# State space layer: the last column of each state kept by ScalarE, the residual added by TensorE in PSUM and copied out by ScalarE

## The chip, the cores and the metric

The kernel runs on one core of a Trainium2 chip. The metric is the device time of one execution in microseconds. Its engines work on queues of their own and meet at semaphores: TensorE (PE in the profile), VectorE (DVE), ScalarE (ACT), GpSimd (POOL) and SyncE (SP), whose queue here issues the DMAs.

## What is computed

An image of 2 x 256 channels x 4096 positions goes through a group norm, a state space layer, attention with eight heads and a mixture of eight experts. The change touches the state space layer alone. Cut to what matters:

```python
def step(h, inp):
    dt_t, b_t, c_t, x_t = inp
    dA = jnp.exp(dt_t[:, :, None] * A)
    h = dA * h + dt_t[:, :, None] * b_t[:, None, :] * x_t[:, :, None]
    y = jnp.einsum('bdn,bn->bd', h, c_t)
    return (h, y)
_, ys = jax.lax.scan(step, h0, seq)
y = ys.transpose(1, 0, 2) + xin * D_skip
y = y * silu(z)
out = y @ W_out
...
x = x + _L0_conv_ref(_gn(x), ...)
```

There are 512 inner channels and 16 states for each. All is in 32-bit floats.

## The kernel before

`state_space_layer` cuts the 2 x 4096 positions into 16 chunks of 512 (T). The 512 inner channels are four tiles m of 128 partitions. A chunk c runs 16 steps, one for each state n, and in the gaps of these steps it prepares chunk c+1 (norm, input product, convolution, dt, B and C). The loop `pairs` holds two chunks. The order on each engine is written out by hand; every engine has a `chunk` function with the loop over n.

One step n, over the engines:
- ScalarE, `decay(c, j, n)`: four Exp (one for each m) into `dec[:, n % 2]`. Two buffers, so it waits until the scans of state n-2 are done (`states_ready`). Behind each decay stands `prepare(n, ...)`, the work for chunk c+1.
- VectorE, `scan_step`: for each half (two m) two drives `psd = dtx * B` (L491) and two scans (L502) that make the state `st[:, n % 4, m]` over the 512 positions. Between the first two drives and the first two scans stands `keep_last` of the state before, n-1 (L480): it copies the last column of `st` for all four m, times `keep` (0 where a new image begins, else 1), into `last[:, n-1]`, where the scan of the next chunk begins.
- GpSimd: multiplies the state by C in place, in two halves of 128x1024 (L579). It waits for `last_kept`, as it overwrites the column, and for the drives (`drive_ready`) of the same half of the next step, which VectorE issues behind the scans.
- TensorE, `sum_states`: adds the products into `psy` in PSUM by an ident product (L669), two steps later.
- SyncE: loads the rows of B and C three steps ahead (`load_bc`), when GpSimd has freed a buffer.

Once a chunk there are: `gate` (VectorE, step 2, `psy * silu(z)`, L469), `out_product` (TensorE, step 2, L655), `residual` (VectorE, step 4: `xr + psp`, two additions, L475), the store of `xr` (SyncE, step 6), `times_rstd` (GpSimd, step 2, two products of 128x512 between the multiplies of states 1 and 2, L566), `gain` (ScalarE, step 3, waits for times_rstd, L331), `copy_xz` (ScalarE, steps 5, 6, 9, 14, L341), `copy_conv` (steps 7 and 8, L347), `silu_conv` (step 9, a Silu between two table loads, L352), `dt_and_dtx` (VectorE, step 14, L459 and L463) and `subtract_mean` (VectorE, step 15, L447).

Of the kernel before, what the change touches and what calls it, by code (L numbers as in the profile page):

```python
# [7 lines left out]
ALU = mybir.AluOpType  # L8
# [33 lines left out]
def ds1(i):  # L42
    return bass.ds(i, 1)
# [94 lines left out]
def state_space_layer(nc, sems, ctx, x, w, scale_of, shift_of, bc_rows, x1):  # L138
# [18 lines left out]
    neg_a = sb("neg_a", [P, MT, NS])  # L157
    keep = sb("keep", [P, NCH + 1])
    epsc = sb("eps", [P, 2])

    ln_g = cols[:, 0:KT]
    ln_b = cols[:, KT:2 * KT]
# [63 lines left out]
    drive_ready = sem("drive_ready")  # L226
    states_ready = sem("states_ready")
    last_kept = sem("last_kept")
    hc_ready = sem("hc_ready")
    slot_free = sem("slot_free")  # L230
    y_gated = sem("y_gated")
# [18 lines left out]
    with nc.Block() as block:  # L250
# [55 lines left out]
        def _(act):  # L306
# [48 lines left out]
            def silu_z(cn, jn):  # L355
                act.wait_ge(xz_copied, 2 * MT * (cn + 1))
                s.activation(sz[jn][:], sz[jn][:], ACT.Silu).then_inc(sz_ready, 1)
                s.preload_act_table_set("natural_log_exp_and_others")

            def keep_rows(cn):  # L360
                G = 2 * NS
                act.wait_ge(bc_ready, cn + 1)
                act.wait_ge(bc_stored, 16 * cn)
                s.activation(bcs[:], psp[0:G, 0], ACT.Copy).then_inc(bc_kept, 1)
                s.activation(dlow[:], psp[G:G + DTR, 0], ACT.Copy).then_inc(dlow_copied, 1)
# [12 lines left out]
            def log_part(cn):  # L378
                act.wait_ge(sp_ready, 2 * cn + 1)
                s.activation(cv[:], cv[:], ACT.Ln, bias=epsc[:, 1:2]).then_inc(sp_ready, 1)  # L380

            def decay(c, j, n):
                if n == 0:
                    act.wait_ge(dt_ready, c + 1)
                act.wait_ge(states_ready, MT * (NS * c + n + 1))
                for m in range(MT):
                    s.activation(dec[:, n % 2, m], dt[j][:, m], ACT.Exp, scale=neg_a[:, m, n:n + 1]).then_inc(dec_ready, 1)  # L387

# [43 lines left out]
            def chunk(c, j):  # L432
                for n in range(NS):
                    decay(c, j, n)
                    prepare(n, c + 1, 1 - j)

            pairs(act, chunk)

        @block.vector
        def _(dve):  # L440
            v = nc.vector

            def subtract_mean(cn):
                dve.wait_ge(mean_ready, cn + 1)
                dve.wait_ge(xz_ready, 2 * MT * cn)
                for k in range(KT):
                    v.tensor_tensor(dn[:, k], xh[:, k], psp[:, 0], ALU.subtract).then_inc(d_ready, 1)  # L447

            def keep_tail(cn):

                dve.wait_ge(conv_ready, MT * cn)
                v.tensor_scalar(xi[:, :, 0:TAPS - 1], xi[:, :, T:T + TAPS - 1], keep[:, ds1(cn)], None,
                                ALU.mult).then_inc(tail_kept, 1)

            def dt_and_dtx(cn, jn):
                dve.wait_ge(u_copied, MT * (cn + 1))
                dve.wait_ge(sp_ready, 2 * cn + 2)

                v.scalar_tensor_tensor(out=dt[jn][:], in0=dt[jn][:], scalar=0.0, in1=cv[:], op0=ALU.max,  # L459
                                       op1=ALU.add).then_inc(dt_ready, 1)  # L460
                dve.wait_ge(dt_ready, cn + 1)
                dve.wait_ge(xc_ready, cn + 1)
                v.tensor_tensor(dtx[jn][:], dt[jn][:], xc[jn][:], ALU.mult).then_inc(dtx_ready, 1)  # L463

            def gate(c, jp):

                dve.wait_ge(slot_free, NS * c + SLOTS)
                dve.wait_ge(sz_ready, c)
                v.tensor_tensor(xc[jp][:], psy[:], sz[jp][:], ALU.mult).then_inc(y_gated, 1)  # L469

            def residual(c):
                dve.wait_ge(xr_loaded, 16 * (c + 1))
                for k in range(KT):
                    dve.wait_ge(out_ready, KT * c + k + 1)
                    v.tensor_tensor(xr[:, k], xr[:, k], psp[:, k], ALU.add).then_inc(x1_ready, 1)  # L475

            def keep_last(c, n):

                dve.wait_ge(states_ready, MT * (NS * c + n + 1 + 2))
                v.tensor_scalar(last[:, n].unsqueeze(2), st[:, n % SLOTS, :, T - 1:T], keep[:, ds1(c + 1)], None,  # L480
                                ALU.mult).then_inc(last_kept, 1)

            def scan_step(c, j, n):
                if n == 0:
                    dve.wait_ge(dtx_ready, c + 1)
                dve.wait_ge(bc_loaded[n % BC_SLOTS], 16 * (NS // BC_SLOTS * c + n // BC_SLOTS + 1))
                for half in range(2):
                    ms = range(half * MT // 2, (half + 1) * MT // 2)
                    for m in ms:
                        dve.wait_ge(states_ready, MT * (NS * c + n + 2) + m - 1)  # L490
                        v.tensor_tensor(psd[:, m % 2], dtx[j][:, m], bcb[:, n % BC_SLOTS, 0], ALU.mult).then_inc(drive_ready, 1)  # L491
                    if half == 0:
                        if n == 0:
                            keep_last(c - 1, NS - 1)
                        else:
                            keep_last(c, n - 1)
                        dve.wait_ge(slot_free, NS * c + n + 1)
                        dve.wait_ge(last_kept, NS * c + n + 1)
                    for m in ms:
                        dve.wait_ge(drive_ready, MT * (NS * c + n) + m + 1)  # L500
                        dve.wait_ge(dec_ready, MT * (NS * c + n) + m + 1)
                        v.tensor_tensor_scan(st[:, n % SLOTS, m], dec[:, n % 2, m], psd[:, m % 2], last[:, n, m:m + 1],  # L502
                                             ALU.mult, ALU.add).then_inc(states_ready, 1)

            v.memset(keep[:], 1.0).then_inc(set_up, 1)
            v.memset(epsc[:, 0:1], LN_EPS)
            v.memset(epsc[:, 1:2], 1.0).then_inc(set_up, 1)
            dve.wait_ge(set_up, 1)
            for b in range(B + 1):
                v.memset(keep[:, b * CPB:b * CPB + 1], 0.0)  # L510
            v.memset(xi[:], 0.0).then_inc(set_up, 1)
            v.memset(last[:], 0.0).then_inc(last_kept, NS - 1)

            v.memset(psy[:], 0.0).then_inc(slot_free, SLOTS - LAG)
            v.memset(st[:], 0.0).then_inc(hc_ready, 2 * LAG)
            v.memset(sz[1][:], 0.0).then_inc(states_ready, 2 * MT)
            v.memset(xc[1][:], 0.0)
            v.memset(cv[:], 0.0).then_inc(set_up, 1)
            dve.wait_ge(w_loaded, 16 * len(WLOADS))  # L520
            dve.wait_ge(set_up, 4)
            for m in range(MT):
                for k in range(TAPS):
                    v.tensor_scalar(tap_diag[:, m, k], ident[:], taps[:, m, k:k + 1], None, ALU.mult).then_inc(diag_ready, 1)
                v.tensor_scalar(skip_diag[:, m], ident[:], d_skip[:, m:m + 1], None, ALU.mult).then_inc(diag_ready, 1)

            def prepare(n, cn, jn):
                if n == 2:
                    keep_tail(cn)
                if n == 14:  # L530
                    dt_and_dtx(cn, jn)

            def before_scan(n, cn, jn):
                if n == 15:
                    subtract_mean(cn + 1)

            subtract_mean(0)
            for n in range(NS):
                before_scan(n, 0, 0)
                prepare(n, 0, 0)  # L540

            def chunk(c, j):
                for n in range(NS):
                    if n == 2:
                        gate(c, 1 - j)
                    if n == 4:
                        residual(c)
                    before_scan(n, c + 1, 1 - j)
                    scan_step(c, j, n)
                    prepare(n, c + 1, 1 - j)  # L550

            pairs(dve, chunk)
            keep_last(NCH - 1, NS - 1)
            v.memset(epsc[:, 0:1], LN_EPS).then_inc(drive_ready, MT)
            gate(NCH, 1)
            residual(NCH)

        @block.gpsimd
        def _(pool):
# [25 lines left out]
        def _(pe):  # L585
# [61 lines left out]
            def out_product(c, jp, at_end=False):  # L647
                pe.wait_ge(y_gated, c + 1)

                pe.wait_ge(d_ready, KT * (c + 2))  # L650
                if not at_end:
                    pe.wait_ge(ln_ready, c + 2)
                for k in range(KT):
                    for m in range(MT):
                        ins = t.matmul(psp[:, k], w_out[:, m, k * P:(k + 1) * P], xc[jp][:, m],  # L655
                                       start=(m == 0), stop=(m == MT - 1))
                    ins.then_inc(out_ready, 1)

            def sum_states(c, i, j):

# [1358 lines left out]
```

## Time and profile before

| | us |
|---|---|
| median of 3 runs | 7310.07 (7303.1 to 7311.94) |
| profiled execution | 7309.93 |
| its span | 7307.7 |
| VectorE busy over the span | 5750.8 |
| TensorE busy over the span | 6696.4 |
| the layer's 16 chunks, first scan step to last keep_last | 132.8 to 2216.0 |

### The profile page before, as it was taken

How to read it: one execution, taken by the hardware profiler on the slowest of the kernel's cores; microseconds unless marked ns; L12 is line 12 of the kernel's file. 1: busy time of each engine (PE TensorE's matmuls, PEld its weight loads, DVE VectorE, ACT ScalarE, POOL GpSimd, SP SyncE). 2: the span in 40 equal slices, each digit the busy share in tenths (PEclk: the TensorE clock that was granted, in tenths of full speed). 3: DMA queues.
4: the chain of work that ended last, by engine and by line, in shares of the span. 5: the costliest groups of instructions: out<-in, count | busy, mean ns of one | idle time of the engine just before them, and what ended most of it. 6: DMA issues, size and time to landing. Idle time of an engine off the chain costs nothing. (4 is left out here: it accounts for less than half of the span.)

```text
span 7307.7 us, 187918 instructions
## 1 busy us (share of the span) xinstructions
PE 6696.4 (92%) x70098; PEld 3621.6 (50%) x70098; DVE 5750.8 (79%) x8087; ACT 4048.8 (55%) x4504; POOL 3633.9 (50%) x1970
## 2 busy tenths in 40 slices
PE   5889888888888989999999999999999978999999
PEld 2333333333333446666665666666666653434443
DVE  5999999999994488888888888888888874444444
ACT  3555555555553436666666667676666653333333
POOL 1656566565660037677676767677776750000000
PEclk9989999899998979999999999999999988999999
DMA  2222222222224620101001010100001021211111
GB/s 89 82 75 78 76 77 82 75 77 76 78 81 134 189 63 11 38 11 32 17 17 31 9 40 9 40 9 24 24 16 33 11 73 59 78 52 58 73 52 67
DMA packets 186936, 403.95 MB, mean 55 GB/s; under 512 B 29827, under 2 KB 101855, under 8 KB 183530
## 3 DMA queue, kind: packets, MB, share of 16 engines
q1 hardware_dynamic: 186090, 392.56, 16.8%
q8 instruction: 545, 8.93, 0.5%
q14 instruction: 301, 2.47, 0.1%
HBM read 314.24 MB, written 78.21 MB: 54 GB/s over the span
## 5 line engine op out<-in xcount | busy, mean ns | idle before, releaser
L1244 DVE TENSOR_REDUCE at_mx<-at_ps_m 128x1 f32<-128x512 f32 x4184 | 2783.4, 690 | 520.3 <-PE at_ps_m L1335 436.8
L1234 ACT ACTIVATE at_ex<-at_ps_s,score_scale 128x1024 f32<-128x1024 f32 x2048 | 2276.2, 1114 | 1123.5 <-PE at_ps_s L1361 839.6
L1207 POOL TENSOR_TENSOR at_es<-at_ex 128x1024 f32<-128x1024 f32 x960 | 2280.7, 2378 | 935.8 <-ACT at_ex L1234 934.6
L1335 PE MATMUL at_ps_m<-at_k_max,at_q 96*32 96x512 f16 x16736 | 1803.8, 387 | 27.3 <-DVE at_identm L1271 17.3
L579 POOL TENSOR_TENSOR l_st<-l_st,l_bcb 128x1024 f32<-128x1024 f32 x512 | 1203.8, 2351 | 882.3 <-DVE l_last L480 565.5
L1361 PE MATMUL at_ps_s<-at_q,at_k_main 99*32 99x512 f16 x16392 | 1355.3, 382 | 23.7 <-issue 23.7
L1377 PE MATMUL at_ps_o<-at_ex,at_v 128*32 128x256 f32 x16384 | 1321.1, 381 | 13.5 <-issue 13.1
L502 DVE TENSOR_TENSOR_SCAN l_st<-l_dec,l_last,l_psd 128x512 f32<-128x512 f32 x1024 | 1248.7, 1258 | 1.9 <-ACT l_dec L387 1.7
L669 PE MATMUL l_psy<-l_st,l_ident 128*128 128x512 f32 x2064 | 1007.8, 637 | 227.5 <-POOL l_st L579 226.2
L669 PEld LDWEIGHTS l_psy<-l_st,l_ident 128*128 128x128 f32 x2064 | 409.7, 203 | 806.3 <-issue 490.1
L1335 PEld LDWEIGHTS at_ps_m<-at_k_max,at_q 96*32 96x32 f16 x16736 | 592.9, 96 | 372.2 <-DVE at_mx L1244 65.1
L387 ACT ACTIVATE l_dec<-l_dt,l_neg_a 128x512 f32<-128x512 f32 x1024 | 651.9, 713 | 195.1 <-DVE l_st L502 195.1
L1361 PEld LDWEIGHTS at_ps_s<-at_q,at_k_main 99*32 99x32 f16 x16392 | 586.4, 97 | 327.9 <-issue 50.9
L1377 PEld LDWEIGHTS at_ps_o<-at_ex,at_v 128*32 128x32 f32 x16384 | 587.1, 110 | 298.3 <-ACT at_ex L1234 144.9
L491 DVE TENSOR_TENSOR l_psd<-l_dtx,l_bcb 128x512 f32<-128x512 f32 x1024 | 710.8, 737 | 6.9 <-DVE l_st L502 4.7
L1387 PE MATMUL at_ps_o<-at_es,at_ones 128*32 128x256 f32 x7680 | 619.5, 379 | 0.0
L1801 PE MATMUL ex_psh<-ex_xn,ex_w 128*128 128x512 f32 x1032 | 510.2, 641 | 0.0
L1814 PE MATMUL ex_psy<-ex_hg,ex_w 128*128 128x512 f32 x1024 | 466.3, 598 | 36.4 <-DVE ex_hg L1672 36.4
L1387 PEld LDWEIGHTS at_ps_o<-at_es,at_ones 128*32 128x32 f32 x7680 | 288.8, 111 | 124.8 <-POOL at_es L1207 5.1
L1814 PEld LDWEIGHTS ex_psy<-ex_hg,ex_w 128*128 128x128 f32 x1024 | 191.8, 190 | 296.4 <-issue 234.8
L1801 PEld LDWEIGHTS ex_psh<-ex_xn,ex_w 128*128 128x128 f32 x1032 | 206.1, 205 | 259.0 <-issue 258.6
L1620 ACT ACTIVATE ex_hg<-ex_psh,ex_b 128x512 f32<-128x512 f32 x256 | 166.0, 683 | 248.7 <-PE ex_psh L1801 247.8
(222 smaller groups left out, 5021.9 us busy)
## 6 DMA issues: line engine op xcount, KB each, us to landing
l_bcb<-bc_rows SPq DMA_DIRECT2D x259, 512.0 KB, 3.7
ex_gb<-gates SPq DMA_DIRECT2D x17, 2048.0 KB, 7.0
at_v<-v_rows SPq DMA_DIRECT2D x36, 512.0 KB, 4.4
v_rows<-qkv_vt SPq DMA_DIRECT2D x64, 256.0 KB, 2.9
at_k_max<-k_parts SPq DMA_DIRECT2D x108, 128.0 KB, 2.7
at_k_main<-k_parts SPq DMA_DIRECT2D x108, 128.0 KB, 2.7
at_q<-q_parts SPq DMA_DIRECT2D x198, 64.0 KB, 2.0
l_xb<-in_x SPq DMA_DIRECT2D x18, 512.0 KB, 4.8
```

What stands on the lines that cost most here:

```text
L491: v.tensor_tensor(psd[:, m % 2], dtx[j][:, m], bcb[:, n % BC_SLOTS, 0], ALU.mult).then_inc(drive_ready, 1)
L502: v.tensor_tensor_scan(st[:, n % SLOTS, m], dec[:, n % 2, m], psd[:, m % 2], last[:, n, m:m + 1], ALU.mult, ALU.add).then_inc(states_ready, 1)
L579: g.tensor_tensor(part, part, bcb[:, n % BC_SLOTS, 1].unsqueeze(1).to_broadcast([P, MT // 2, T]), ALU.mult).then_inc(hc_ready, 1)
L669: ins = t.matmul(psy[:, m], ident[:], st[:, n % SLOTS, m], start=False, stop=(n == NS - 1), skip_group_check=True)
L1207: g.tensor_tensor(es[:, i % ES], ex[:, e], ex[:, e + 1], ALU.add).then_inc(es_ready, 1)
L1234: nc.scalar.activation(ex[:, k % EX], ps_s[:, k % 2], ACT.Exp, scale=scale_col).then_inc(ex_ready, 1)
L1244: v.tensor_reduce(mx[:, par, u // (2 * QT), u % (2 * QT):u % (2 * QT) + 1], ps_m[:, slot % BANKS], AX.X, ALU.max)\
L1335: ins = t.matmul(ps_m[rows, slot % BANKS], q_st[c % QB][0:3 * HD, s, q * P + rows.start:q * P + rows.stop], k_max[:, s, kc * T:(kc + 1) * ...
L1361: ins = t.matmul(ps_s[rows, k % 2, s], k_main[:, s, k * P + rows.start:k * P + rows.stop], q_st[c % QB][:, s], start=True, stop=True)
L1377: ins = t.matmul(ps_o[rows, 0:QH], v_sb[:, k, s * 2 * HD:s * 2 * HD + HD], ex[:, k % EX, s, qh * QH:(qh + 1) * QH], start=(k == 0), stop=( ...
L1387: ins = t.matmul(ps_o[rows, QH:T], ones[:], es[:, i % ES, s, qh * QH:(qh + 1) * QH], start=False, stop=False, skip_group_check=True)
L1801: ins = t.matmul(psh[:, e % 2, m], w1[:, e, k, m * P:(m + 1) * P], xn[j][:, k], start=(k == 0), stop=(k == KT - 1))
```

## The change

Four things are edited. `keep_last` goes from VectorE to ScalarE: there `decay(n)` begins with keep_last of state n-2 (for n = 0 and 1 of states 14 and 15 of the chunk before), on the wait that decay had; the factor comes from a new two-column tile `kept`, written once a chunk at step 1. `residual` leaves VectorE: TensorE adds `xr` to the sum in PSUM by an ident product behind the four products of `out_product`, and ScalarE copies the result over `xr` at step 4, behind decay(4) and ahead of prepare(4). TensorE waits for `xr_loaded` before the first of these. `last_kept` starts at NS - LAG = 14.

```diff
             def decay(c, j, n):
                 if n == 0:
                     act.wait_ge(dt_ready, c + 1)
-                act.wait_ge(states_ready, MT * (NS * c + n + 1))
+                if n < LAG:
+                    keep_last(c - 1, 1 - j, NS + n - LAG)
+                else:
+                    keep_last(c, j, n - LAG)
...
+            def residual(c):
+                for k in range(KT):
+                    act.wait_ge(out_ready, KT * c + k + 1)
+                    s.activation(xr[:, k], psp[:, k], ACT.Copy).then_inc(x1_ready, 1)
...
+            def keep_last(c, j, n):
+
+                act.wait_ge(kept_ready, c + 2)
+                act.wait_ge(states_ready, MT * (NS * c + n + 1 + 2))
+                s.activation(last[:, n].unsqueeze(2), st[:, n % SLOTS, :, T - 1:T], ACT.Identity, scale=kept[:, j:j + 1])\
+                    .then_inc(last_kept, 1)
...
             def chunk(c, j):
                 for n in range(NS):
                     decay(c, j, n)
+                    if n == LAG - 1:
+                        s.activation(kept[:, j:j + 1], keep[:, ds1(c + 1)], ACT.Copy).then_inc(kept_ready, 1)
+                    if n == 4:
+                        residual(c)
                     prepare(n, c + 1, 1 - j)
...
-            def residual(c):
-                dve.wait_ge(xr_loaded, 16 * (c + 1))
-                for k in range(KT):
-                    dve.wait_ge(out_ready, KT * c + k + 1)
-                    v.tensor_tensor(xr[:, k], xr[:, k], psp[:, k], ALU.add).then_inc(x1_ready, 1)
-
-            def keep_last(c, n):
-
-                dve.wait_ge(states_ready, MT * (NS * c + n + 1 + 2))
-                v.tensor_scalar(last[:, n].unsqueeze(2), st[:, n % SLOTS, :, T - 1:T], keep[:, ds1(c + 1)], None,
-                                ALU.mult).then_inc(last_kept, 1)
...
-                        if n == 0:
-                            keep_last(c - 1, NS - 1)
-                        else:
-                            keep_last(c, n - 1)
...
                 for k in range(KT):
                     for m in range(MT):
-                        ins = t.matmul(psp[:, k], w_out[:, m, k * P:(k + 1) * P], xc[jp][:, m],
-                                       start=(m == 0), stop=(m == MT - 1))
-                    ins.then_inc(out_ready, 1)
+                        t.matmul(psp[:, k], w_out[:, m, k * P:(k + 1) * P], xc[jp][:, m],
+                                       start=(m == 0), stop=False)
+                    if k == 0:
+                        pe.wait_ge(xr_loaded, 16 * (c + 1))
+                    t.matmul(psp[:, k], ident[:], xr[:, k], start=False, stop=True).then_inc(out_ready, 1)
```

Behind the loop ScalarE runs the last two keep_last and the last residual.

## Rows read from the trace of the kernel before

**Rows 1.** The page, first part: busy us, share, instructions of each engine.

```profile
PE 6696.4 (92%) x70098; PEld 3621.6 (50%) x70098; DVE 5750.8 (79%) x8087; ACT 4048.8 (55%) x4504; POOL 3633.9 (50%) x1970
```

**Rows 2.** Stretch of four chunks: us, busy PE, PEld, DVE, ACT, POOL, clock, DMA.

```profile
1042.00:1562.00 520.00, 450.17 (x960) 186.29 (x960) 517.74 (x608) 283.41 (x404) 314.40 (x136) 0.93 0.24 77
```

**Rows 3.** VectorE by line, 132.8 to 2216: count, busy, mean ns, idle before.

```profile
L502 DVE TENSOR_TENSOR_SCAN l_st<-l_dec,l_last,l_psd 128x512 f32<-128x512 f32 x1024 | 1248.7, 1258 | 1.9 <-ACT l_dec L387 1.7
L491 DVE TENSOR_TENSOR l_psd<-l_dtx,l_bcb 128x512 f32<-128x512 f32 x1023 | 710.2, 737 | 6.9 <-DVE l_st L502 4.7 <-issue 2.2
L480 DVE TENSOR_SCALAR l_last<-l_st,l_keep 128x4 f32<-128x4 f32 x257 | 71.9, 280 | 0.0
```

**Rows 4.** Timeline of VectorE, steps 2 to 4 of a chunk: start, us, instruction.

```profile
801.37 0.22 DVE L480 TENSOR_SCALAR l_last<-l_st,l_keep 128x4 f32<-128x4 f32 x1
801.50 2.44 DVE L502 TENSOR_TENSOR_SCAN l_st<-l_dec,l_last,l_psd 128x512 f32<-128x512 f32 x2
803.86 1.40 DVE L491 TENSOR_TENSOR l_psd<-l_dtx,l_bcb 128x512 f32<-128x512 f32 x2
805.18 2.44 DVE L502 TENSOR_TENSOR_SCAN l_st<-l_dec,l_last,l_psd 128x512 f32<-128x512 f32 x2
...
807.66 2.36 DVE L491 TENSOR_TENSOR l_psd<-l_dtx,l_bcb 128x512 f32<-128x512 f32 x2
809.93 1.23 DVE L480 TENSOR_SCALAR l_last<-l_st,l_keep 128x4 f32<-128x4 f32 x1
...
817.13 1.25 DVE L475 TENSOR_TENSOR l_xr<-l_xr,l_psp 128x512 f32<-128x512 f32 x2
```

**Rows 5.** The same timeline: the first drives of steps 5 to 9.

```profile
825.68 1.30 DVE L491 TENSOR_TENSOR l_psd<-l_dtx,l_bcb 128x512 f32<-128x512 f32 x2
...
833.10 1.31 DVE L491 TENSOR_TENSOR l_psd<-l_dtx,l_bcb 128x512 f32<-128x512 f32 x2
...
840.51 1.30 DVE L491 TENSOR_TENSOR l_psd<-l_dtx,l_bcb 128x512 f32<-128x512 f32 x2
...
847.91 1.31 DVE L491 TENSOR_TENSOR l_psd<-l_dtx,l_bcb 128x512 f32<-128x512 f32 x2
...
855.31 1.31 DVE L491 TENSOR_TENSOR l_psd<-l_dtx,l_bcb 128x512 f32<-128x512 f32 x2
```

**Rows 6.** Timeline of GpSimd, the same chunk, beside rows 4.

```profile
801.76 2.34 POOL L579 TENSOR_TENSOR l_st<-l_st,l_bcb 128x1024 f32<-128x1024 f32 x1 [3.63 <-DVE l_last L480]
805.34 2.35 POOL L579 TENSOR_TENSOR l_st<-l_st,l_bcb 128x1024 f32<-128x1024 f32 x1 [1.24 <-DVE l_psd L491]
807.64 3.49 POOL L566 TENSOR_TENSOR l_dn<-l_dn,l_rs 128x512 f32<-128x512 f32 x2
```

**Rows 7.** Timeline of ScalarE, the same chunk: gain, then decays 4, 6, 8, 9, 10.

```profile
811.16 1.52 ACT L331 ACTIVATE l_dn<-l_dn,l_cols 128x512 f32<-128x512 f32 x2 [10.51 <-POOL l_dn L566]
812.59 2.54 ACT L387 ACTIVATE l_dec<-l_dt,l_neg_a 128x512 f32<-128x512 f32 x4
...
826.83 2.55 ACT L387 ACTIVATE l_dec<-l_dt,l_neg_a 128x512 f32<-128x512 f32 x4
...
844.50 2.55 ACT L387 ACTIVATE l_dec<-l_dt,l_neg_a 128x512 f32<-128x512 f32 x4
...
854.80 2.55 ACT L387 ACTIVATE l_dec<-l_dt,l_neg_a 128x512 f32<-128x512 f32 x4
...
862.86 2.55 ACT L387 ACTIVATE l_dec<-l_dt,l_neg_a 128x512 f32<-128x512 f32 x4
```

**Rows 8.** Timeline of TensorE, the same chunk: out_product, then the sums of steps 3, 4.

```profile
808.97 7.03 PE L655 MATMUL l_psp<-l_xc,l_w_out 128*128 128x512 f32 x16
815.83 7.03 PE L669 MATMUL l_psy<-l_st,l_ident 128*128 128x512 f32 x16
```

**Rows 9.** Line 133, ScalarE: ns least, median, most; start; form.

```profile
L133 ACT ACTIVATE gn_lnv<-gn_ps,gn_eps x1: 263/263/263, 36.7 to 36.7; 128x4 f32<-128x4 f32 x1
```

**Rows 10.** Waits over 132 to 2216: us in total, times, longest.

```profile
POOL l_st L579 <- DVE l_last L480: 565.5, 254, 61.7
```

More of the change, by code:

```diff
@@ L159, in state_space_layer @@
     epsc = sb("eps", [P, 2])
+    kept = sb("kept", [P, 2])
     ln_g = cols[:, 0:KT]
@@ L228, in state_space_layer @@
     last_kept = sem("last_kept")
+    kept_ready = sem("kept_ready")
     hc_ready = sem("hc_ready")
@@ L434, in chunk @@
                     decay(c, j, n)
+                    if n == LAG - 1:
+                        s.activation(kept[:, j:j + 1], keep[:, ds1(c + 1)], ACT.Copy).then_inc(kept_ready, 1)
+                    if n == 4:
+                        residual(c)
                     prepare(n, c + 1, 1 - j)
             pairs(act, chunk)
+            for n in range(NS - LAG, NS):
+                keep_last(NCH - 1, 1, n)
+            residual(NCH)
         @block.vector
@@ L511, in _ @@
             v.memset(xi[:], 0.0).then_inc(set_up, 1)
-            v.memset(last[:], 0.0).then_inc(last_kept, NS - 1)
+            v.memset(kept[:], 1.0).then_inc(kept_ready, 1)
+            v.memset(last[:], 0.0).then_inc(last_kept, NS - LAG)
             v.memset(psy[:], 0.0).then_inc(slot_free, SLOTS - LAG)
@@ L545, in chunk @@
                         gate(c, 1 - j)
-                    if n == 4:
-                        residual(c)
                     before_scan(n, c + 1, 1 - j)
@@ L552, in _ @@
             pairs(dve, chunk)
-            keep_last(NCH - 1, NS - 1)
             v.memset(epsc[:, 0:1], LN_EPS).then_inc(drive_ready, MT)
             gate(NCH, 1)
-            residual(NCH)
         @block.gpsimd
```

## The prediction

> **What bounds the kernel now.** I read the page first: over the whole span TensorE is busy 92%, VectorE 79% [rows 1], but that is a mean over five layers. The change touches one of them, the state space layer, so I looked at a stretch of four of its chunks: there VectorE is busy 517.7 of 520 us, TensorE 450, GpSimd 314, ScalarE 283 [rows 2]. VectorE sets the pace and its queue is never empty. A chunk takes 130.1 us: 256 steps lie between 132.8 and 2216 us, 16 to a chunk. A time saved on VectorE is a gain only as long as nothing else makes VectorE wait. The groups by line say what VectorE does [rows 3], and the timelines of the four engines over one chunk (its gate ends at 800.17 us) say who waits for whom [rows 4 to 8].
>
> One step on VectorE is: two drives (L491, 0.60 us from start to start), keep_last, two scans (1.18 each), two drives, two scans; 7.40 us [rows 4, 5]. GpSimd multiplies the same state in two halves of 2.35 us, each started when a pair of drives is done. So each multiply lies beside a pair of scans (2.36 us): 801.76 to 804.10 beside the scans from 801.50, and the next drives start at 803.86. The two fit into each other almost without play.
>
> That play matters because of what step 3 shows. There GpSimd runs times_rstd, two products of 128x512 that need 1.17 each (half of 2.35) but take 3.49 together, and the two drives beside them take 2.36 in place of 1.28; keep_last takes 1.23 in place of 0.22; the scan behind it, 1.14 later, is not lengthened [rows 4, 6]. All 16 chunks show it. I read it as: a drive (two SBUF inputs) or keep_last and a GpSimd product exclude each other, instruction by instruction and in turn; scans run free. In the Trainium skill, SBUF — State Buffer, section "SBUF: two separate sides", the pair of ports that VectorE and GpSimd share is an exclusive lock held for a whole instruction, taken by VectorE with two SBUF inputs. The trace agrees (1.23 against 0.22). By a plain sharing of bandwidth a late product would cost little, and the time would be that of rival 2.
>
> **The change, part by part.** *keep_last leaves VectorE.* 16 a chunk. From its start to the next scan's start is 0.13 us (801.37 to 801.50), not its 0.22. GpSimd's first half now waits for its semaphore: it starts 0.26 after the scans start, against 0.16 in the second half (805.34 behind 805.18). That 0.10 makes the next drives 1.32 long in place of 1.21 (803.86 to 805.18). Both go: 0.13 + 0.11 = about 0.25 us a step, 4.0 a chunk. In step 3 the 1.0 us that keep_last waits for GpSimd goes as well.
>
> *The residual leaves VectorE.* Two additions, 817.13 to 818.31: 1.18 us a chunk. Sum of the gains: 4.0 + 1.0 + 1.2 = 6.2 us a chunk.
>
> *The residual on TensorE.* Two more products with ident. 16 matmul records of L655 span 6.86 us (808.97 to 815.83), two records a product, so 0.86 a product and 1.72 a chunk [rows 8]. TensorE is back to back from the gate to after step 9, so all that ScalarE gets from it in steps 5 to 9 comes 1.7 later. xr is loaded at step 1, and lands before: no wait.
>
> *The residual on ScalarE.* Two copies of 0.6, when the products are done (about 817.8), end 818.3; TensorE needs them at 824.4 (815.83, sixteen records of sums, 1.72), the store at step 6. Free, and decay(5) was at 817.24, which has slack. The store and loads on SyncE keep their order.
>
> *keep_last on ScalarE.* One 128x4 operation ahead of decay(n), for state n-2, and a 128x1 copy a chunk. The nearest row is an ACTIVATE of 128x4 at 0.26 us [rows 9]; bounds 0.1 (it overlaps its neighbours) and 0.5 (with the semaphore's way). I take 0.25, plus 0.15 until GpSimd starts (VectorE's own way was 0.17: 801.59 to 801.76). ScalarE has the room, but not the place: it works in order, and keep_last(n-2) is queued behind all that step n-1 gave it. Behind it wait GpSimd's multiply, then TensorE's sum. In time means: before the drives of step n-1 are done, 1.2 us after scans(n-2) end. The start of decay(n) in the trace tells when keep_last(n-2) will run [rows 5, 7]:
> - decay(4) 812.59, behind gain, which waits 10.51 for times_rstd; scans(2) end at 807.6: late by 5.0
> - decay(6) 826.83, scans(4) end 825.7: 1.1, and 1.7 + 0.7 more by the above
> - decay(8) 844.50 against 840.6: 3.9; decay(9) 854.80 against 848.0: 6.8; decay(10) 862.86 against 855.4: 7.5, since copies wait for conv products and the Silu has two table loads
> - decays 1, 2, 3, 5, 12: at once. 13 and 14: 2.3 and 1.9.
>
> *What a late keep_last costs.* GpSimd's multiply misses its pair of scans, then holds one of a pair of drives for 2.35 us, in turn with VectorE, as in step 3. It doesn't stay late: the second half is ready behind it, and takes the next free moment. So each miss costs VectorE about 2.3.
>
> I walked through one chunk with these durations: VectorE's start of step 3, 4, 5, ... before [rows 4, 5], and then:
> - step 3: 807.4 (before 807.7); the first multiply of state 2 is ready at 812.75 (gain 810.9 to 812.4, keep_last, way), with the scans all but done; step 4 at 815.6 (before 818.3), where the second half holds a drive: 2.3
> - step 5: 825.0 (825.7). keep_last(4) at 828.6, behind copy_xz, which came 1.7 later: one drive held, 2.3
> - step 6: 834.4 (833.1); no miss. Step 7: 841.5 (840.5). keep_last(6) at 845.9; its first half finds the scans, the second holds a drive of step 8: 2.3
> - step 8: 848.6 (847.9). keep_last(7) at 856.2; both drives of step 9 held: 3.3
> - step 9: 857.9 (855.3). keep_last(8) at 864.6 (TensorE's delay, decay(9), 4.5 of silu_conv, two copies): 2.3
> - step 10: 870.5 (862.7, one step of 7.40 after 855.3). VectorE is now 7.8 later, and ScalarE no longer late. dec is never waited for.
>
> From step 10 to the next gate are 8 steps: gain 8 x 0.25 = 2.0; small delays at steps 13 (0.7) and 0 (0.3) cost 1.0. TensorE's sum(10) waits for the multiply until 870.7, and has it back before dt_product. Sum: 7.8 - 2.0 + 1.0 = 6.8 us a chunk longer, 16 x 6.8 = 109. After the last chunk the two products stand on the path: 1.7. The profiled execution took 7309.9 us (span 7307.7), 0.1 from the median 7310.1. Forecast 7309.9 + 109 + 1.7 = about 7420.
>
> **The rivals.** *1. VectorE gets its full gain (faster).* A late multiply slips in without holding drives, and dec comes in time: 6.2 x 16 = 99, less 1.7: 7213. For it: GpSimd is busy 314 of 520, VectorE was the bound. Against: the step 3 rows. It decides where ScalarE's keep_last comes under 1.2 us after the scans; eight of 16 don't (steps 4, 6, 8 to 11, 13, 14) [rows 5, 7]. Chance 0.12.
> *2. The bound moves to dec.* Without held drives VectorE would be early at step 10 by 3.2, and TensorE late by 1.7; dec(10) would be ready at 862.86 + 1.7 + 0.25 + 0.7 = 865.5, the scan was at 864.1: +1.4, less 2.0 after it: -0.6 x 16 = -10, 7302, no change. Chance 0.10.
> *3. More misses.* With keep_last at 0.5, steps 13 and 14 (late by 2.3 and 1.9, which allow 1.2) miss too: 2 x 2.35 x 16 = 75 more, 7495. Chance 0.10.
> *4. Fewer.* Half of the misses hit drives that aren't there: 13 x 16 / 2 = about 100 less, 7320 to 7370. Chance 0.08.
>
> **How the numbers follow.** The forecast has 0.60, and 7375 to 7475 as its own range (keep_last's bounds 0.1 to 0.5 move single misses of 2.3 x 16 = 37). Rival 1 is left out (0.12) and the end of 3: range 7290 to 7490. About 0.2% (15 us) is what a measurement can tell: slower 0.76 (forecast, 3, 4 but for its edge), same 0.10, faster 0.14.
>
> **What would show it.** The step: L491's mean above 0.737 with drives of 2 to 3 us in steps 4, 5, 8 and 9; GpSimd's L579 waiting for ScalarE's l_last (0 before) in place of VectorE's 565 [rows 10], and single multiplies longer than 2.38, having waited for a drive; scans unchanged at 1.26. The quiet steps should be 7.15. VectorE still at 98% busy, since held drives count as busy. If steps 5 to 10 are 7.15 too, the lock was misread; if VectorE idles for l_dec in steps 9 and 10, rival 2. Wrong too if the 128x4 on ScalarE costs over 0.5, or if the small products at the step's edge win turns otherwise than in step 3.

## The result and the profile after

The changed kernel takes 7470.9 us (median, 7462.88 to 7478.66), the kernel before 7308.8: slower by 162 us, ratio 1.0222, 95% interval 1.0205 to 1.0238. The forecast was 7420, the range 7290 to 7490.

First the page of the changed kernel, busy time by engine (before: [rows 1]), and the lines of VectorE from the first scan to the last (before: [rows 3]):

```profile
PE 6761.8 (91%) x70166; PEld 3729.5 (50%) x70166; DVE 5912.8 (79%) x7797; ACT 4117.5 (55%) x4812; POOL 3672.4 (49%) x1970
```

```profile
L510 DVE TENSOR_TENSOR_SCAN l_st<-l_dec,l_last,l_psd 128x512 f32<-128x512 f32 x1024 | 1249.2, 1259 | 1.0 <-ACT l_dec L404 1.0
L503 DVE TENSOR_TENSOR l_psd<-l_dtx,l_bcb 128x512 f32<-128x512 f32 x1022 | 933.1, 956 | 7.3 <-issue 4.5 <-DVE l_st L510 2.9
L487 DVE TENSOR_TENSOR l_dtx<-l_dt,l_xc 128x2048 f32<-128x2048 f32 x16 | 44.8, 2799 | 0.6
```

VectorE lost 290 instructions and is busy for longer. The scans are as they were. The drives went from 737 ns to 956 ns in the mean, 710.2 to 933.1 us. They are the same instructions on the same data (the counts differ by records missing from the trace): the profile shows a drive that has started and can't go on as a longer drive. VectorE's scans still wait only 1.0 us for l_dec.

The sum: drives +222.9 and dtx +8.1 (36.7 us before), by their durations; keep_last -49 (256 x 0.13 and 16 x 1.0 in step 3) and additions -19 (16 x 1.18), by the distance between starts. Together +163, which is the whole difference of 162.

The waits of the layer say what GpSimd now waits for (before: [rows 10], VectorE's l_last):

```profile
POOL l_st L584 <- DVE l_psd L503: 503.3, 311, 61.4
POOL l_st L584 <- ACT l_last L393: 501.4, 128, 7.1
```

128 times it is ScalarE's keep_last that a multiply of GpSimd waits for last; GpSimd then stands idle for up to 7.1 us.

Where that hits: steps 8 and 9 of the chunk whose gate starts at 848.48 us, on VectorE (before, the first drives of these steps took 1.31, the second ones 1.4 as in step 2: [rows 4, 5]), then on ScalarE and GpSimd:

```profile
897.91 3.40 DVE L503 TENSOR_TENSOR l_psd<-l_dtx,l_bcb 128x512 f32<-128x512 f32 x2
901.23 2.44 DVE L510 TENSOR_TENSOR_SCAN l_st<-l_dec,l_last,l_psd 128x512 f32<-128x512 f32 x2
903.59 1.27 DVE L503 TENSOR_TENSOR l_psd<-l_dtx,l_bcb 128x512 f32<-128x512 f32 x2
904.77 2.44 DVE L510 TENSOR_TENSOR_SCAN l_st<-l_dec,l_last,l_psd 128x512 f32<-128x512 f32 x2
907.14 4.31 DVE L503 TENSOR_TENSOR l_psd<-l_dtx,l_bcb 128x512 f32<-128x512 f32 x2
911.37 2.44 DVE L510 TENSOR_TENSOR_SCAN l_st<-l_dec,l_last,l_psd 128x512 f32<-128x512 f32 x2
913.73 3.45 DVE L503 TENSOR_TENSOR l_psd<-l_dtx,l_bcb 128x512 f32<-128x512 f32 x2
```

```profile
895.00 0.29 ACT L393 ACTIVATE l_last<-l_st,l_kept 128x4 f32<-128x4 f32 x1
...
905.31 0.29 ACT L393 ACTIVATE l_last<-l_st,l_kept 128x4 f32<-128x4 f32 x1
...
913.55 0.30 ACT L393 ACTIVATE l_last<-l_st,l_kept 128x4 f32<-128x4 f32 x1
```

```profile
895.47 4.69 POOL L584 TENSOR_TENSOR l_st<-l_st,l_bcb 128x1024 f32<-128x1024 f32 x2 [4.54 <-ACT l_last L393]
905.77 5.13 POOL L584 TENSOR_TENSOR l_st<-l_st,l_bcb 128x1024 f32<-128x1024 f32 x2 [5.62 <-ACT l_last L393]
914.02 2.60 POOL L584 TENSOR_TENSOR l_st<-l_st,l_bcb 128x1024 f32<-128x1024 f32 x1 [3.13 <-ACT l_last L393]
```

keep_last of state 6, at 895.00, is 4.1 us behind the end of its scans, and the second half of its multiply holds the first drives of step 8: 3.40 us. keep_last of state 7 could have run when scans(7) ended, at about 898; ScalarE reaches it at 905.31, behind the copies of step 8. The multiply starts at 905.77, has only 1.4 us of scans left, and its two halves run on through the first drives of step 9: 4.31 us in place of 1.3. Then state 8, with keep_last at 913.55: its first half holds the second drives of step 9, 3.45 us. GpSimd has the same two halves to multiply as before; it does it at the wrong time.

By step, from the start of a step's first drive to that of the next, mean of 14 chunks, the second to the fifteenth (us). The walk's column is worked out from the prediction: up to step 9 the differences of its step starts, from step 10 on the time before less 0.25 a step, plus its two small delays:

| step | before | walk | changed |
|---|---|---|---|
| 3 | 10.66 | 8.2 | 8.11 |
| 4 | 7.38 | 9.4 | 9.53 |
| 5, 6 together | 14.82 | 16.5 | 16.70 |
| 7 | 7.40 | 7.1 | 7.13 |
| 8 | 7.41 | 9.3 | 9.23 |
| 9 | 7.41 | 12.6 | 12.24 |
| 10, 11 together | 14.87 | 14.3 | 14.34 |
| 12 | 7.41 | 7.15 | 7.99 |
| 13 | 7.41 | 7.85 | 8.13 |
| 14 | 13.16 | 12.9 | 15.30 |
| 15, 0, 1, 2 together | 32.38 | 31.7 | 31.65 |
| chunk | 130.3 | | 140.3 |

### The profile page after: what moved, and what is told of

The parts are those of the page before. It is cut to its first block and busy times, and to the rows that moved or that the text cites. A ratio compares the mean times of both kernels' runs of the same rounds, so it can differ in the third digit from the quotient of the medians.

```text
span 7470.2 us, 188089 instructions
## 1 busy us (share of the span) xinstructions
PE 6761.8 (91%) x70166; PEld 3729.5 (50%) x70166; DVE 5912.8 (79%) x7797; ACT 4117.5 (55%) x4812; POOL 3672.4 (49%) x1970
## 5 line engine op out<-in xcount | busy, mean ns | idle before, releaser
L1342 PE MATMUL at_ps_m<-at_k_max,at_q 96*32 96x512 f16 x16736 | 1846.6, 387 | 46.4 <-issue 20.1
L584 POOL TENSOR_TENSOR l_st<-l_st,l_bcb 128x1024 f32<-128x1024 f32 x512 | 1243.5, 2434 | 1004.7 <-DVE l_psd L503 503.3
L1368 PE MATMUL at_ps_s<-at_q,at_k_main 99*32 99x512 f16 x16392 | 1371.0, 380 | 24.8 <-issue 24.7
L1384 PE MATMUL at_ps_o<-at_ex,at_v 128*32 128x256 f32 x16384 | 1340.6, 380 | 14.0 <-issue 14.0
L676 PE MATMUL l_psy<-l_st,l_ident 128*128 128x512 f32 x2064 | 1056.6, 661 | 319.5 <-POOL l_st L584 319.2
L503 DVE TENSOR_TENSOR l_psd<-l_dtx,l_bcb 128x512 f32<-128x512 f32 x1024 | 934.4, 955 | 7.3 <-issue 4.5
L676 PEld LDWEIGHTS l_psy<-l_st,l_ident 128*128 128x128 f32 x2064 | 426.8, 212 | 927.6 <-issue 508.7
L1342 PEld LDWEIGHTS at_ps_m<-at_k_max,at_q 96*32 96x32 f16 x16736 | 626.6, 95 | 368.2 <-DVE at_mx L1251 65.4
L1368 PEld LDWEIGHTS at_ps_s<-at_q,at_k_main 99*32 99x32 f16 x16392 | 619.0, 97 | 283.0 <-issue 29.5
L1384 PEld LDWEIGHTS at_ps_o<-at_ex,at_v 128*32 128x32 f32 x16384 | 605.1, 110 | 284.2 <-ACT at_ex L1241 144.9
```

The costliest lines, as they stand in the source:

```text
L584: g.tensor_tensor(part, part, bcb[:, n % BC_SLOTS, 1].unsqueeze(1).to_broadcast([P, MT // 2, T]), ALU.mult).then_inc(hc_ready, 1)
L676: ins = t.matmul(psy[:, m], ident[:], st[:, n % SLOTS, m], start=False, stop=(n == NS - 1), skip_group_check=True)
L1342: ins = t.matmul(ps_m[rows, slot % BANKS], q_st[c % QB][0:3 * HD, s, q * P + rows.start:q * P + rows.stop], k_max[:, s, kc * T:(kc + 1) * ...
L1368: ins = t.matmul(ps_s[rows, k % 2, s], k_main[:, s, k * P + rows.start:k * P + rows.stop], q_st[c % QB][:, s], start=True, stop=True)
L1384: ins = t.matmul(ps_o[rows, 0:QH], v_sb[:, k, s * 2 * HD:s * 2 * HD + HD], ex[:, k % EX, s, qh * QH:(qh + 1) * QH], start=(k == 0), stop=( ...
```

## The experiments

The theory is that of the prediction: a keep_last that ScalarE reaches late makes GpSimd's multiply miss its pair of scans, and the multiply then holds a drive. Rivals: TensorE's added products or l_dec are the bound; a keep_last on ScalarE costs wherever it stands.

**One part alone: keep_last.**

```diff
-                    s.activation(xr[:, k], psp[:, k], ACT.Copy).then_inc(x1_ready, 1)
...
+                    v.tensor_tensor(xr[:, k], xr[:, k], psp[:, k], ALU.add).then_inc(x1_ready, 1)
...
-                    t.matmul(psp[:, k], ident[:], xr[:, k], start=False, stop=True).then_inc(out_ready, 1)
```

> keep_last on ScalarE as in the change; the residual added by VectorE as before, and no ident product for it on TensorE. Held-drive theory (a keep_last queued late on ScalarE makes GpSimd's multiply miss its pair of scans, and it then holds a drive of VectorE): most of the loss is here, since decays 4, 8, 9, 10, 13 and 14 are late without the residual's help: about 10 us a chunk less some 2.3 for the miss at step 5, plus 1.2 for the additions: 7430 to 7470. Rival (TensorE's 1.72 us a chunk more is the cause, the held drives only follow it): 7250 to 7320, as keep_last's gain is then kept.

Measured: 7448.7 us, ratio 1.0195 (1.0179 to 1.021). So 142 of the 162 us come with keep_last, without any added product, inside the theory's 7430 to 7470. Its chunk is 139.3 us, against 140.3 with the residual moved too.

**The other part alone: the residual.**

> The residual in PSUM and its copy on ScalarE as in the change; keep_last on VectorE as before. Held-drive theory: no drive is held beyond the 16 of step 3. VectorE is 1.18 us early at step 4, but dec(10) comes 1.72 later and was only 0.5 before its scan, so VectorE waits about 2.4 for l_dec at steps 9 and 10 of each chunk: 7310 + 16 x 1.2 + 1.7 = 7331, with 16 x 2.4 = 38 us of idle time before the scans by l_dec. Rival (a VectorE saving is a saving): 7310 - 19 + 2 = 7293. Rival that TensorE's added work is the whole loss of the change: 7440 or more.

Measured: 7324.6 us, ratio 1.0026 (1.0015 to 1.0037). VectorE has two additions a chunk less, and the kernel is slower by 18 us. The wait of its scans, before 1.7 us in all:

```profile
DVE l_st L504 <- ACT l_dec L392: 36.1, 31, 2.7
```

36 us, where 38 were expected: the 19 us saved on VectorE at step 4 are lost, and as much again, at steps 9 and 10 (8.97 and 8.01 us, before 7.41 and 7.46), since dec(9) and dec(10) hang on TensorE, which got 1.72 us more to do. In the changed kernel this wait is 1.0 us, as the held drives make VectorE later than dec.

**A late multiply by itself.** Nothing is moved; GpSimd's first half waits half a step longer:

```diff
-    pool.wait_ge(drive_ready, MT * (NS * c + n + 1) + (half + 1) * MT // 2)
+    pool.wait_ge(drive_ready, MT * (NS * c + n + 1) + MT)
```

> The kernel before, with one edit: GpSimd's first half waits for all four drives of the next step, not two. Both halves then come half a step late, every step, with keep_last, TensorE and ScalarE as before. Held-drive theory: the second half is ready behind the first and holds one drive of 2.35 in each step, so 256 x about 2.2 = 560: 7850 to 7950, and one of four drives in each step at 2.8 us. Rival (a late multiply costs nothing by itself): 7310 to 7340, with drives of 0.7 us.

Measured: 7742.6 us, ratio 1.0597 (1.0578 to 1.0617). Two steps on VectorE, and GpSimd's two halves between them:

```profile
968.39 3.46 DVE L491 TENSOR_TENSOR l_psd<-l_dtx,l_bcb 128x512 f32<-128x512 f32 x2
971.76 0.22 DVE L480 TENSOR_SCALAR l_last<-l_st,l_keep 128x4 f32<-128x4 f32 x1
971.90 2.44 DVE L502 TENSOR_TENSOR_SCAN l_st<-l_dec,l_last,l_psd 128x512 f32<-128x512 f32 x2
974.26 1.27 DVE L491 TENSOR_TENSOR l_psd<-l_dtx,l_bcb 128x512 f32<-128x512 f32 x2
975.44 2.44 DVE L502 TENSOR_TENSOR_SCAN l_st<-l_dec,l_last,l_psd 128x512 f32<-128x512 f32 x2
977.81 3.46 DVE L491 TENSOR_TENSOR l_psd<-l_dtx,l_bcb 128x512 f32<-128x512 f32 x2
```

```profile
975.61 5.10 POOL L579 TENSOR_TENSOR l_st<-l_st,l_bcb 128x1024 f32<-128x1024 f32 x2 [4.31 <-DVE l_psd L491]
```

The drives at 977.81 take 3.46 in place of 1.30: one held drive costs 2.16. The step is 9.42 us long, 2.0 more than before. Nothing moved to ScalarE or TensorE here, and the scans wait only 0.6 us for l_dec: the late multiply does it alone. The total came short of my 7850: a step costs 2.0 and not 2.2, and some cost less (step 2 nothing, 3 and 4 0.9 and 1.0, 15 nothing), though step 14 costs 4.0.

**The size of the product.** GpSimd multiplies only 256 of the 512 columns, in the changed kernel and, as a control, in the kernel before. Both leave the other half out, so neither computes the layer:

```diff
-    part = st[:, n % SLOTS, half * MT // 2:(half + 1) * MT // 2]
+    part = st[:, n % SLOTS, half * MT // 2:(half + 1) * MT // 2, T // 2:T]
```

> The changed kernel with GpSimd multiplying only the second 256 of the 512 columns of each state (the other half is left unmultiplied, so y is not the layer's): each multiply is 1.17 us in place of 2.35, all else the same. Held-drive theory: a multiply that comes late by up to 1.2 us still fits beside the scans, and one that misses holds a drive for at most 1.1. To be read against before_half_product: most of the 162 us is gone, 7280 to 7340, drives never above 1.9 us. Rival (order and load of ScalarE and TensorE are the cause): still 7430 or more.

> The kernel before with the same halved multiply (half of each state's columns left unmultiplied), as the control of after_half_product. Both theories: VectorE is the bound, so little changes; the first drive behind the first multiply is 0.70 in place of 0.81, so 256 x 0.1 = 27 us less: 7280.

Measured: 7313.5 (1.0011, 1.0002 to 1.002) and the control 7274.8 (0.996, 0.9944 to 0.9975). The distance between the two is 39 us where it was 162. The drives over eight chunks, first with the change, then the control:

```profile
L503 DVE TENSOR_TENSOR l_psd<-l_dtx,l_bcb 128x512 f32<-128x512 f32 x510 | 355.4, 741 | 3.8 <-DVE l_st L510 2.8 <-issue 1.1
L491 DVE TENSOR_TENSOR l_psd<-l_dtx,l_bcb 128x512 f32<-128x512 f32 x518 | 339.0, 699 | 4.3 <-issue 3.4 <-DVE l_st L502 0.9
```

741 against 699 ns is about 40 us over the layer: some drives are still held, where 223 us were added with the full product. Beside it stands another wait, the one of residual_only, again the change first and then the control:

```profile
DVE l_st L510 <- ACT l_dec L404: 71.2, 36, 3.1
DVE l_st L502 <- ACT l_dec L387: 26.3, 33, 1.0
```

That is 45 us more. So with short products rival 2 of the prediction comes true in part: once drives are hardly held, l_dec is next.

**Only where ScalarE is in time.** keep_last of states 15, 0, 1, 3, 5 and 10 on ScalarE, of the other ten on VectorE, residual on VectorE:

```diff
-                act.wait_ge(states_ready, MT * (NS * c + n + 1))
+                if (n - LAG) % NS not in ACT_KEEPS:
+                    act.wait_ge(states_ready, MT * (NS * c + n + 1))
+                elif n < LAG:
+                    keep_last(c - 1, 1 - j, NS + n - LAG)
+                else:
+                    keep_last(c, j, n - LAG)
```

> keep_last is shared out: ScalarE keeps the columns of states 15, 0, 1, 3, 5 and 10, for which its decay starts within 0.6 us of the scans' end in the kernel before, and VectorE keeps the other ten as before, with a semaphore each; the residual stays on VectorE. Held-drive theory: six steps a chunk are 0.25 us shorter and no drive is held; of the three between gate and step 10 at most 0.5 us counts, since dec(10) then sets the end: 0.5 + 0.5 + 0.25 = 1.25 a chunk, 7290 (7284 to 7300). Rival (ScalarE's keep_last is costly wherever it stands): 7330 or more.

Measured: 7292.5 us, ratio 0.9982 (0.9973 to 0.9991). The same instruction on the same engine is now a gain, of 14 us. The rival that it costs wherever it stands falls.

**Placed.** 14 of the 16 on ScalarE, each at a place that ScalarE reaches about when the scans end, decays 9 and 10 earlier, the residual on VectorE (core of the edit, in ScalarE's order):

```diff
                 if n == 3:
+                    keep_of(2)
                     gain(cn)
...
                     copy_xz(cn, jn, 2 * XZ_COPY.index(n))
+                    keep_of({5: 4, 6: 5, 14: 13}.get(n))
                     copy_xz(cn, jn, 2 * XZ_COPY.index(n) + 1)
...
+                    if n in (8, 9):
+                        decay(c, j, n + 1)
                     prepare(n, c + 1, 1 - j, ...)
```

> keep_last on ScalarE for 14 of 16 states (9 and 11 stay on VectorE), but each put where ScalarE reaches it within about 0.8 us of the scans' end: ahead of gain (state 2), between the two copies of steps 5, 6, 7 and 14 (4, 5, 6, 13), ahead of the exponential of step 13 (12) and the square of step 15 (14), and decays 9 and 10 with keep_last of 7 and 8 moved ahead of the convolution copies and the Silu. Residual on VectorE as before. Held-drive theory: no drive is held beyond step 3, 14 x 0.25 + 1.0 = 4.5 us a chunk: 7307 - 72 = 7235, up to 7260 where a placing is off by one. Rival (a keep_last on ScalarE costs wherever it stands, or dec becomes the bound): above 7300.

Measured: 7269.3 us, ratio 0.9952 (0.9938 to 0.9965): faster than both kernels, by 36 us than the one before, and 9 us above the most that I expected (7260). Steps 0, 4, 6, 8, 9 and 11 are 7.15 to 7.20 us. Where it missed most is step 3 (10.41 us, before 10.66), on VectorE and GpSimd:

```profile
795.39 2.36 DVE L527 TENSOR_TENSOR l_psd<-l_dtx,l_bcb 128x512 f32<-128x512 f32 x2
797.66 2.44 DVE L536 TENSOR_TENSOR_SCAN l_st<-l_dec,l_last,l_psd 128x512 f32<-128x512 f32 x2
800.02 2.32 DVE L527 TENSOR_TENSOR l_psd<-l_dtx,l_bcb 128x512 f32<-128x512 f32 x2
```

```profile
795.37 3.49 POOL L603 TENSOR_TENSOR l_dn<-l_dn,l_rs 128x512 f32<-128x512 f32 x2
798.82 2.37 POOL L616 TENSOR_TENSOR l_st<-l_st,l_bcb 128x1024 f32<-128x1024 f32 x1
```

keep_last no longer waits 1.0 us for times_rstd, and the scans start 1.0 us earlier. But GpSimd's multiply has to wait for the end of times_rstd as before: it starts at 798.82, 1.2 us into the scans, ends at 801.19, and holds the next drive for the same 1.0 (2.32 in place of 1.3). That 1.0 us a chunk, 16 us, was counted as a gain and isn't one.

**Placed, with the residual of the change.**

> placed_keeps and the residual as in the change (ident product on TensorE, copy on ScalarE at step 4). Here decays 9 and 10 come early, so TensorE's 1.72 us should not reach l_dec: held-drive theory 1.18 us a chunk less than placed_keeps, and 1.7 more at the end: 7235 - 17 = 7218 (to 7245). Rival (TensorE's added work reaches the path by another way): no faster than placed_keeps, or up to 28 us slower.

Measured: 7302.3 us, ratio 0.9995 (0.9986 to 1.0004): 33 us more than placed_keeps. l_dec is not the reason (0.9 us). The 1.72 us of TensorE make the copies of steps 5 to 7 late, and the keep_last placed between them: steps 5 and 7 are 8.58 and 8.36 us (7.26 and 7.70 without). Step 4 is 8.28 (7.15 without): the second copy of the residual waits on ScalarE for TensorE until 814.75, keep_last of state 3 stands behind it, and one drive of that step takes 2.35. The rival was right here, by held drives, and by somewhat more than its 28 us.

**Placed, second try.** State 6 ahead of both copies, state 13 back on VectorE.

> placed_keeps with keep_last of state 6 ahead of both convolution copies of step 7, not between them, and that of state 13 back on VectorE. Held-drive theory: the 0.4 us by which the drive of step 7 was held and the 0.2 us mean of step 14 go, 0.25 us of keep_last comes back: about 0.4 us a chunk less, 7263 (7258 to 7270). Rival (placing no longer matters): 7269 to 7275.

Measured: 7274.0 us, ratio 0.9955 (0.9942 to 0.9969): no better, and outside my 7258 to 7270. Step 7 came down from 7.70 to 7.16 as meant, but then steps 9 and 13 were 0.27 and 0.45 longer: what VectorE gains makes ScalarE later at the next places. I can't tell it from placed_keeps with certainty.

**The misses after step 10.** In the changed kernel TensorE's sum at step 11, always after 3.5 us of idle time, in three chunks:

```profile
926.82 5.40 PE L676 MATMUL l_psy<-l_st,l_ident 128*128 128x512 f32 x8 [3.47 <-POOL l_st L584]
...
1208.02 6.69 PE L676 MATMUL l_psy<-l_st,l_ident 128*128 128x512 f32 x8 [3.46 <-POOL l_st L584]
...
1772.16 3.70 PE L676 MATMUL l_psy<-l_st,l_ident 128*128 128x512 f32 x8 [3.48 <-POOL l_st L584]
```

Of the 14 chunks, seven have 6.5 to 6.7 us, five 5.40 and two 3.70. The same eight records take 3.60 to 3.70 at the full clock; the sum of step 13, after 3.6 us of idle time, is slow too (5.94 at 943.28). The first and the third stretch by windows (span, busy PE, PEld, DVE, ACT, POOL, clock, DMA) show what differs, the granted clock. Its two levels are 1.00 and 0.50 of full speed (2.4 and 1.2 GHz), so 0.68 means that part of the sum ran at the lower one:

```profile
926.80:932.20 5.40, 5.38 (x9) 2.08 (x9) 5.40 (x7) 2.69 (x5) 2.96 (x2) 0.68 0.62 194
...
1772.10:1775.90 3.80, 3.74 (x9) 1.55 (x10) 3.80 (x5) 2.73 (x5) 2.36 (x2) 1.00 0.72 206
```

The same wait brought the lower level in twelve of the 14 chunks. The experiment fills the wait with products that nobody reads:

```diff
+                    if n == 11:
+                        pe.wait_ge(xz_copied, 2 * MT * (c + 1) + MT + 2)
+                        for _ in range(4):
+                            t.matmul(psp[:, 1], ident[:], xc[1 - j][:, 0], start=True, stop=True)
                     sum_states(c, n, j)
```

> The changed kernel with four products of 128x512 that nobody reads (ident times xc into the idle bank of psp) ahead of sum_states at step 11, where TensorE stood idle for 3.47 us and then took 5.40 us for eight records in place of 3.6 at a granted clock of 0.67. Theory (the misses at steps 12 to 14, which the prediction did not have, come from TensorE's clock after that idle time: dt_product and copy_u are 1.8 us late): the eight records take 3.7, dt_product comes 1.8 us earlier, keep_last of state 11 is in time, and about one held drive a chunk goes: 7435 to 7455. Rival (the lateness after step 10 is only ScalarE's own order): 7465 to 7480.

```profile
914.98 3.60 PE L712 MATMUL l_psp<-l_xc,l_ident 128*128 128x512 f32 x8
918.62 3.70 PE L676 MATMUL l_psy<-l_st,l_ident 128*128 128x512 f32 x8
922.25 1.98 PE L650 MATMUL l_psp<-l_dlow,l_w_dt 16*128 16x512 f32 x4
925.79 5.40 PE L676 MATMUL l_psy<-l_st,l_ident 128*128 128x512 f32 x8 [1.57 <-POOL l_st L584]
```

Measured: 7443.0 us, ratio 1.019 (1.0174 to 1.0205): 28 us less than the changed kernel, by giving TensorE more to do. The sum takes 3.70 again, now in all 14 chunks, and dt_product starts 3.63 after it in place of 5.33. The keep_last of states 11, 12 and 13 come 1.4, 1.9 and 1.2 us after the end of their scans, where they came 3.5, 2.6 and 3.7 us after it. Step 14 falls from 15.30 to 13.54 us; steps 12 and 13 together stay as they were (16.1). The two chunks of the changed kernel with a sum of 3.70 say the same: their steps 12 to 14 take 30.0 us, those of the other twelve 31.3 to 32.6. The next sum is slow now (5.40, at 925.79), so what is left of the late steps may come from there too; I didn't try it.

## Why the prediction was right, and where it was off

**That VectorE is the bound and its time is held, not idle:** right. Its scans wait 1.0 us for l_dec, and the whole 162 us stand in its own rows.

**The held drive:** right, shown by late_multiply alone and by the halved products. The Trainium skill's lock (SBUF — State Buffer, "SBUF: two separate sides") is borne out by more rows than step 3 had: 3.46 against 1.30 us with nothing else changed. Its price was put at 2.3, and at 3.3 where both drives are held; one held drive costs 2.1 to 2.16, both cost 3.0 (4.31 against 1.3).

**Which keep_lasts are late, up to step 10:** right. The walk had 63.1 us from the start of step 3 to that of step 10, measured were 62.9 (before 55.1). Only the split between steps 5 and 6 was off: the miss falls on one or the other, by chunk.

**After step 10: this step failed.** The walk gave "small delays at steps 13 (0.7) and 0 (0.3)" and said that TensorE "has it back before dt_product". It hasn't. Steps 12 to 14 took 31.4 us, the walk had 27.9. That is 3.5 a chunk, 56 us, and the forecast was 51 too low: +111 forecast, +162 measured. The walk had no term for a slow sum. By the price that the prediction gives TensorE's records (6.86 us for 16) the sum at step 11 would take 3.4 us; it took 5.4 to 6.7 in twelve of 14 chunks. dt_product, copy_u and with them the keep_last of states 11 to 13 came later and missed. changed_filled gives 28 of the 51 us to this one sum. The rest stands in steps 12 and 13, where the keep_last of states 11 and 12 are still 1.4 and 1.9 us late and the walk had next to nothing; no run parts its causes. The walk also left out that dtx in step 14 can be held, 8 us in all.

**The gain of 0.25 us a step:** right, quiet steps are 7.16 against 7.40. **The 1.0 us of step 3:** wrong as a gain by itself (placed_keeps). In the changed kernel it didn't show, since step 4 was held anyway and the walk had that.

**keep_last on ScalarE at 0.25 us:** 0.29 long, and 0.19 to 0.20 from its start to the next Exp. **The residual:** copied at 865.51 and 866.55 in time, as said. On its own it was costed at a saving of 1.18 and a delay of 1.72 without a sum; residual_only shows the sum to be a loss of 18 us.

**The rivals.** 1 (7213) fell: no kernel came under 7269. 2, l_dec, was not the bound here, but is what lies behind the held drives, as residual_only and after_half_product show. 3, more misses at steps 13 and 14, is what happened in part (7471 of 7495), and about half of it by another cause than its own: not a keep_last of 0.5 us (it is 0.29), but a slow sum on TensorE. That 7471 still lies inside the range owes something to luck: the range was wide for the price of keep_last, and it was another term that moved.

## What to carry to other kernels

A small step that gates another engine's work must run when its input is ready, not merely on an engine with time to spare: ask what is queued ahead of it on the new engine at that moment. Where two engines exclude each other and their work fits into each other's free time, the start of the one is worth more than its length; lay out one period with all starts before moving anything. And place the moved step by the trace: the same operation cost 142 us at the head of each decay; 14 of the 16, each placed where ScalarE stands when the scans end, gave 36.

## What the runs showed that I had not expected

- TensorE's 1.72 us a chunk never reached l_dec in placed_keeps_residual, and the kernel was still 33 us slower, through the keep_lasts that stand behind copies of its results. A place that is good in one kernel is late in the next.
- Four products that nobody reads made it 28 us faster, because TensorE's sum after 3.47 us of waiting ran in part at the lower clock (0.68 in the mean). In the Trainium skill, TensorE: Matmul & The Clock Gate, section "What's actually happening", the lower level of 1.2 GHz is that of an idle engine; the row of 5.40 us against 3.70 agrees. Two of 14 chunks kept the full clock through the same wait.
- A hold that one instruction sheds goes to the next one: 1.0 us on keep_last in the kernel before, 1.0 us on the second pair of drives without it.
